# kk and W1 products as alternating 64-row matmuls of two sequences, in place of zero-padded 128-row ones

## The edit

The weights `w_kf` and `w_1` are held as 64 x 256 copies in both halves of the partitions, with no zeros. Each matmul reads the 64 rows of one parity, of the weights and of `hT`; the parity now alternates from one matmul to the next (`i % 2`), and the half of the outputs is `i // 2`. The bank of matmul `i`, the waits and the count of instructions are as they were; the readers of `hidT` follow the new order of `i`.

```diff
-        w_kf = wl[:, 640:1152].rearrange("p (a n) -> p a n", a=2)
-        w_1 = wl[:, 1152:1664].rearrange("p (a n) -> p a n", a=2)
+        w_kf = wl[:, 640:896]
+        w_1 = wl[:, 1152:1408]
...
+        def rows_of(par):
+
+            return slice(par * C, (par + 1) * C)
...
-                                         hidT[:, 2 * par + k, q * BANK:(q + 1) * BANK], start=k == 0, stop=k == 1)
+                                         hidT[:, 2 * k + par, q * BANK:(q + 1) * BANK], start=k == 0, stop=k == 1)
...
-                    pe.matmul(ps[:, i, :], w_kf[:, i // 2, i % 2 * P:(i % 2 + 1) * P],
-                              hT[:, q * BANK:(q + 1) * BANK], start=True, stop=True).then_inc(sem("kk_proj"), 1)
+                    pe.matmul(ps[:, i, :], w_kf[rows_of(i % 2), i // 2 * P:(i // 2 + 1) * P],
+                              hT[rows_of(i % 2), q * BANK:(q + 1) * BANK], start=True, stop=True)\
+                        .then_inc(sem("kk_proj"), 1)
...
-                                   bias=col(HID_B + i % 2)).then_inc(sem("hid_ready"), 1)
+                                   bias=col(HID_B + i // 2)).then_inc(sem("hid_ready"), 1)
...
-                                         hidT[:, i, q * BANK:(q + 1) * BANK], start=True, stop=True)
+                                         hidT[:, 2 * k + par, q * BANK:(q + 1) * BANK], start=True, stop=True)
...
-                    pe.matmul(ps[:, HID_BANKS[(4 * q + i) % 6], :], w_1[:, i // 2, i % 2 * P:(i % 2 + 1) * P],
-                              hT[:, q * BANK:(q + 1) * BANK], start=True, stop=True).then_inc(sem("hid_proj"), 1)
+                    pe.matmul(ps[:, HID_BANKS[(4 * q + i) % 6], :], w_1[rows_of(i % 2), i // 2 * P:(i // 2 + 1) * P],
+                              hT[rows_of(i % 2), q * BANK:(q + 1) * BANK], start=True, stop=True)\
+                        .then_inc(sem("hid_proj"), 1)
...
-                    last = pe.matmul(ps[:, t % 4, :], hidT[:, t % 2 * 2 + k, t // 2 * P:(t // 2 + 1) * P],
+                    last = pe.matmul(ps[:, t % 4, :], hidT[:, 2 * k + t % 2, t // 2 * P:(t // 2 + 1) * P],
...
-                sp.dma_start(w_kf[r, par, :], a[L + "Wk_ffn"]).then_inc(sem("wl_in"), 16)
-                sp.dma_start(w_1[r, par, :], a["L1_ffn_W1"]).then_inc(sem("wl_in"), 16)
+                sp.dma_start(w_kf[r, :], a[L + "Wk_ffn"]).then_inc(sem("wl_in"), 16)
+                sp.dma_start(w_1[r, :], a["L1_ffn_W1"]).then_inc(sem("wl_in"), 16)
```

## The computation

```python
# h: (32, 128, 64)
# recurrent block, second half; C = 64, HID = 256
h2 = _ln(x, g2, b2)
kk = jnp.square(jax.nn.relu(h2 @ Wk_ffn))              # Wk_ffn (64, 256)
x = x + jax.nn.sigmoid(h2 @ Wr_ffn) * (kk @ Wv_ffn)    # Wv_ffn (256, 64)
...
# expert block; E = 8
H = jax.nn.gelu(xf @ W1 + b1, approximate=False)       # W1 (64, 256)
probs = jax.nn.softmax((H @ Wg + bg) / TEMP, axis=-1)
assign = jnp.argmax(probs, axis=-1)
for e in range(Wd.shape[0]):
    y = H @ Wd[e] + bd[e]
    sel = (assign == e)[:, None]
    out = out + jnp.where(sel, probs[:, e:e + 1] * y, 0.0)
```

## Where the time went without the edit

| | |
|---|---|
| time, median of 3 runs | 982.55 us (982.03 to 987.8) |
| profiled execution, span | 982.4 us |
| TensorE matmul busy | 711.3 us (72%), 3718 instructions |
| TensorE weight load busy | 420.0 us (43%), 3749 instructions |
| VectorE busy | 750.8 us (76%) |
| ScalarE busy | 546.5 us (56%) |
| chain that ended last, by engine | PE 53%, VectorE 23%, GpSimd 10%, issue 8%, ScalarE 5% |
| of it, L1483 and L1379 | 2% and 1% in the page's own list of lines |

### One profiled run, no edit

How to read it: one execution, slowest core, us unless ns; L and a number is a source line. 1 busy time by engine, 2 the same in 40 slices (tenths; PEclk the granted TensorE clock), 3 DMA queues, 4 the chain that set the end, 5 groups by cost and what they waited for, 6 DMA issues and landing times.

```text
span 982.4 us, 12535 instructions
## 1 busy us (share of the span) xinstructions
PE 711.3 (72%) x3718; PEld 420.0 (43%) x3749; DVE 750.8 (76%) x1063; ACT 546.5 (56%) x1218; POOL 261.2 (27%) x282
## 2 busy tenths in 40 slices
PE   0243942999899994589999999999372412659996
PEld 0131432444344443366666667666252202324542
DVE  0225926888688888579999999999669899672898
ACT  0134804988688882288778778887232372435000
POOL 7777840000000001033544553554000130100000
PEclk9985965999999998699999999999685665788998
DMA  2232110000000000100000000000000000000000
GB/s 23 23 21 24 15 12 0 0 0 0 1 0 0 0 0 7 37 1 2 0 0 0 0 0 0 0 1 1 1 0 1 0 0 0 1 0 1 1 21 21
DMA packets 18316, 5.25 MB, mean 5 GB/s; under 512 B 16336, under 2 KB 17264, under 8 KB 18288
## 3 DMA queue, kind: packets, MB, share of 16 engines
q0 software_dynamic: 3072, 2.50, 2.9%
q1 hardware_dynamic: 15216, 2.41, 1.4%
HBM read 3.84 MB, written 1.05 MB: 5 GB/s over the span
## 4 chain that ended last, share of the span: by engine, by line
PE 53%; DVE 23%; POOL 10%; issue 8%; ACT 5%; DVEq 0%; DMA 0%; ACTq 0%; POOLq 0%
POOL R L1634 10%; PE ps L570 9%; PE ps L562 5%; PE ps L563 5%; PE ps L826 4%; PE ps L805 4%; PE ps L781 3%; PE ps L846 3%; DVE R L1455 3%; PE ps L638 2%; PE ps L1510 2%; DVE R L1451 2%; ACT R L939 2%; PE ps L1483 2%; PE ps L1379 1%
## 5 line engine op out<-in xcount | busy, mean ns | idle before, releaser
L526 DVE TENSOR_TENSOR R<-R 128x1024 f16<-128x1024 f32 x128 | 156.8, 1225 | 36.4 <-ACT R L497 33.9
L939 ACT ACTIVATE R<-ps,R 128x128 f32<-128x128 f32 x512 | 146.4, 381 | 13.8 <-PE ps L826 8.6
L570 PE MATMUL ps<-R,F 128*128 128x512 f16 x512 | 130.7, 379 | 2.5 <-DVE R L526 2.5
L497 ACT ACTIVATE R<-ps 128x1024 f32<-128x1024 f32 x128 | 129.3, 1022 | 0.0
L562 PE MATMUL ps<-R 128*128 128x512 f16 x256 | 98.1, 383 | 4.8 <-ACT R L497 3.7
L563 PE MATMUL ps<-R 128*128 128x512 f16 x256 | 98.0, 383 | 0.0
L805 PE MATMUL ps<-KZ,qs 128*128 128x512 f32 x256 | 92.2, 442 | 1.1 <-ACT R L939 1.1
L1017 DVE COPY R<-ps 128x512 f32<-128x512 f32 x128 | 87.5, 685 | 7.0 <-PE ps L826 6.1
L1007 DVE TENSOR_REDUCE R<-ps 128x4 f32<-128x512 f32 x128 | 87.2, 682 | 7.1 <-PE ps L807 4.3
L826 PE MATMUL ps<-ident,R 128*128 128x128 f32 x512 | 77.6, 274 | 9.1 <-DVE R L1017 7.2
L495 ACT ACTIVATE R<-ps 128x1024 f16<-128x1024 f32 x64 | 65.5, 1023 | 29.2 <-PE ps L563 28.8
(11 more groups left out here) (330 smaller groups left out, 1507.2 us busy)
## 6 DMA issues: line engine op xcount, KB each, us to landing
R<-L_tok_fourier_table_dram,idx POOLq DMA_INDIRECT x32, 3.2
R<-in_L_ffn_wq_dram SPq DMA_DIRECT2D x32, 1.0 KB
R<-n_L_tok_visit_table_dram,idx POOLq DMA_INDIRECT x32, 2.9
R<-in_L_tok_emb_table_dram,idx POOLq DMA_INDIRECT x32, 3.2
F<-in_L_ffn_Wd_dram SPq DMA_DIRECT2D x2, 256.0 KB
out_dram<-h SPq DMA_DIRECT2D x1, 512.0 KB, 3.3
R<-in_L_ffn_fc_w_dram SPq DMA_DIRECT2D x16, 1.0 KB
cols<-in_L_ffn_fc_b_dram SPq DMA_DIRECT2D x16, 0.1 KB
```

The source lines that it names most:

```text
L497: act.activation(e32[:, u, :].rearrange("p (b n) -> p b n", b=2), s_in, ACT.Exp, scale=1.0 / FSCALE ** 2, accum_out=racc[:, bass.ds(it * ( ...
L526: dve.tensor_tensor(el[:, u, :], e32[:, u, :], eh[:, u, :], ALU.subtract)\
L570: pe.matmul(ps[:, 2 * slot + c, :], F4[:, bass.ds(j, 1), C:3 * C].rearrange("p t c -> p (t c)"), part[:, u, c * BANK:(c + 1) * BANK], star ...
L939: last = act.activation(Pb[:, e, g * P:(g + 1) * P], ps[:, e, g * P:(g + 1) * P], ACT.Exp, bias=negmax[:, e, g:g + 1])
```

## A guess before measuring

The prediction took TensorE to bound both stages, with the Gelus becoming the expert stage's limit after the change. From 982.55 us it took 6.8 us (recurrent) and 4.8 us (expert), giving 971.0 us, range 969.0 to 978.0 us.

## Measured

Faster: a run takes 1.1% less time than it did.

The changed kernel takes 973.67 us (median of 4 runs, 970.68 to 976.55) against 982.62 us (median of 4, 982.03 to 987.8) before. The ratio is 0.9894, with a 95% interval of 0.9867 to 0.992: about 1% faster; by the medians 9 us, 0.9%. The profiled execution has a span of 969.8 us against 982.4 us.

The account below looks back on a forecast made before the run.

Parts of the forecast that it names:

- The step from columns to rows: Both stages: two 64-row matmuls overlap as column-sharing ones do, a pair at the price of one, about 1.8 us a quarter.
- Recurrent stage, 6.8 us forecast: Recurrent stage: four quarters give 7.2 us, less some 0.4 us of waiting for the last squares; TensorE still just leads.
- term of 1.8 us for each of four quarters: Recurrent stage: a quarter falls on TensorE from 5.5 us to about 3.7 us, 4 x 1.8 = 7.2 us in all.
- forecast at 0.4 us: Recurrent stage, end: the last squares are now waited for, which takes some 0.4 us off the gain.
- Expert stage, 4.8 us forecast: Expert stage: the last Gelu ends at about 902.7 us instead of 907.48 us, the first staying at 891.15 us.
- sixteen Gelus need about 11.5 us: Expert stage, ScalarE: sixteen Gelus at 0.69 us and small gaps need about 11.5 us.
- the Gelus would become the limit: Expert stage: the Gelus' about 11.5 us exceeds TensorE's 11.2 us, so they set the time.
- 11.2 us had been forecast for it: Expert stage, TensorE: W1 quarters and logits would need 4 x (1.8 + 1.0) = 11.2 us.
- All behind it moves up with it: Behind the expert stage: everything starts earlier by the full 4.8 us saved there.
- The sum: Whole kernel: 982.55 - 6.8 - 4.8 = 971.0 us.
- The way to slower: Both stages: row halves run in turn, 64 exposed weight loads of 0.2 us add 13 us, 995 us; slower by over 1%: 0.04.

## Looking back

### Why the prediction was right, and where its terms were off

The prediction was a gain of just over 1%, 971.0 us, with a range of 969.0 to 978.0 us; measured were 973.67 us against 982.62 us. That is 0.9% less by the medians; the ratio of all runs is 0.9894, 1.06% less, with an interval of 0.8% to 1.3%. The time lies in the range, and the mechanism is the one forecast; the sizes of both stages' terms were off, in opposite directions, so that the closeness of the sum (11.6 us forecast, 11.0 us in the trace behind the first changed product) owes something to luck.

**The main cause.** The time went because two 64-row matmuls, one on each half of TensorE's rows, run at the same time: the four products of a quarter of the columns take 1.92 us where the four zero-padded ones took 3.63 us. In the trace matmul records start every 0.43 us before, and in pairs, 7 ns apart, every 0.43 us after. It is shown by a kernel in which the Wk_ffn products were of 64 rows too but all read rows 0 to 63: its quarter took 3.63 us, its recurrent stage 25.92 us in place of 19.55 us with both halves at work, and the whole 983.7 us against 984.22 us for the padded kernel beside it. For the W1 products the same test is less clean, as TensorE ran at half its clock throughout: a quarter on one half took 7.12 us at a granted clock of 0.50, which halved, an estimate for full clock, is 3.56 us against 1.92 us. The fewer rows as such are worth nothing. With the Wk_ffn products alone in alternating halves the kernel took 976.34 us (ratio 0.9938), with the W1 products alone 977.1 us (0.9951), and the two gains add up to that of the whole.

**The step from columns to rows** held. The prediction read the overlap from matmuls that shared the array by columns (four 64-column ones in 1.87 us, four 32-column ones in 1.00 us) and took the same for rows. The Trainium skill, in TensorEngine Tiling (Array Packing), Key Properties, says that different tiles of the array can load weights and multiply in parallel. The traces agree: 3.63 us became 1.92 us, a factor of 1.9, with the records of two products starting 7 ns apart.

**Recurrent stage, 6.8 us forecast, 5.95 us measured.** The forecast had the stage right, TensorE leading and VectorE close behind. Its term of 1.8 us for each of four quarters was too large: they fell by 1.56, 1.51, 1.71 and 1.71 us, 6.5 us in place of 7.2 us, and the product by Wr_ffn, which follows the first quarter, rose by 0.20 us. The first quarter runs in part at a lower granted clock, before and after (0.91 over the first 8 us before, 0.94 over the first 6 us after); the rest is a price that the forecast left out, about 0.2 us when the shape of the products changes. It can be read before, where both of these products were 128 rows high and the second and third steps had no change of shape ahead of them:

```profile
846.76 3.80 PE ps L1379 x8
850.57 3.43 PE ps L646 x8
854.00 3.43 PE ps L1379 x8
```

With the Wk_ffn products of 64 rows all on rows 0 to 63, where nothing overlaps, the second and third of these steps took 3.63 us each. In the changed kernel the Wr_ffn product takes 3.63 us as well, and no quarter is below 1.92 us. The Trainium skill, in TensorEngine Tiling (Array Packing), Key Properties, says that a change of the tiling mode drains TensorE. The 0.2 us at these changes agrees with it, though no run here took a drain apart from the load of the first weights. The wait of the last forward product (by Wv_ffn) for VectorE's last squares, forecast at 0.4 us, cost 0.19 us at the wait and about as much again, since the last forward product no longer flows behind the one before it.

**Expert stage, 4.8 us forecast, 6.30 us measured.** The step "sixteen Gelus need about 11.5 us" was mis-sized. It took the duration of one, 0.69 us, for the distance between two. Once their inputs lie ready they start every 0.58 us, and all sixteen, with a wait of 0.49 us in their midst, took 9.96 us (883.69 to 893.65), where they had taken 16.33 us before (891.15 to 907.48). That the Gelus would become the limit held only for the last four of them, 2.41 us of the stage's 12.91 us. Up to there TensorE led. It was busy for 12.3 us, where 11.2 us had been forecast for it: a quarter took 1.92 us and not 1.8 us, and the first two took 4.37 us, as the granted clock was 0.55 in the first 1.6 us. The Trainium skill, in ScalarE: Activation LUTs, What ACT_TABLE_LOAD costs, has back-to-back activations overlap by about 93 ns; here it was 0.69 - 0.58 = 0.11 us.

**"All behind it moves up with it"** did not hold in full in the profiled execution. The sixteen small matmuls right behind the stage (32 records) took 4.90 us in place of 3.68 us, with a granted clock of 0.72 in place of 0.99, and gave back 1.22 us. This is not a fixed price of the change: without the alternation, with an expert stage as short (12.83 us), they took 3.67 us at 1.00; with W1 alone changed they took 4.49 us at 0.80, and with Wk_ffn alone 4.00 us at 0.90. What decides it stays open. The products by the expert weights behind them were slower too (9.08 us for sixteen records in place of 8.66 us), which cost nothing: VectorE's routing ran beside them and reached its first weighting of a product 5.91 us behind the small matmuls, where it had been 5.90 us, and from the small matmuls to the end it was 70.13 us in place of 70.11 us.

**The sum.** From the first Wk_ffn product to the end the trace shows 5.95 + 6.30 - 1.22 = 11.0 us saved, against 11.6 us forecast: two terms off in opposite directions (0.85 us less and 1.5 us more) and one not foreseen (1.22 us less). The medians differ by 9 us only. Profiled executions of the eight kernels reached the first Wk_ffn product, ahead of which they differ only in how two weight tiles are loaded, anywhere between 843.45 and 847.81 us; that scatter is wide enough for the difference between 9 and 11 us, and no run took it apart further.

**The way to slower** was that the two row halves run one after the other and the weight loads no longer hide behind the matmuls, 995 us. It did not happen, and even with one half alone the Wk_ffn quarter stayed at 3.63 us, so its weight loads remained hidden. What could have made the kernel slower was another thing, which the prediction did not see: with the W1 products all in one half the kernel took 1002.97 us, as TensorE stayed at the lower clock (granted clock 0.50) for the whole expert stage of 35.49 us.

**The alternation** named in the change was not needed for the overlap. With the four products of a quarter on the row halves in the order 0, 0, 1, 1, in place of 0, 1, 0, 1, a quarter took 1.93 to 2.07 us and the kernel 974.53 us (ratio 0.9911, interval 0.9876 to 0.9945), which cannot be told from the changed kernel. It helps at one place: the last forward product waits 0.19 us with it and 1.00 us without. With it VectorE begins on the first of its last two inputs at 859.74 us, 0.79 us before the quarter ends; without it both come at the end of the quarter, and VectorE begins at 863.05 us behind an end at 863.03 us.

### What to carry to other kernels

Where two groups of data lie in the two halves of the partitions, zero-padded weights pay for the full array twice: give each product its own 64 rows and its own bank, and the pairs overlap, here by a factor of 1.9. Then ask at once what the consumers can take, and size them by their distance when inputs lie ready (0.58 us here) and not by the duration of one (0.69 us); here the stage with one consumer engine was held up by it at its end, for 2.41 us, and the one with two was not. Read a change of 1% by stages of the trace, from where the change begins: the whole times of the changed kernel alone spread over 5.9 us (970.68 to 976.55 us), more than half of its effect.

### What the runs showed of the hardware that was not expected

- TensorE can stay at 1.2 GHz without ever being idle. With the sixteen W1 products all on rows 0 to 63 the granted clock was 0.50 for 35.5 us, in two kernels, while the engine was busy all the time and a quarter took 7.12 us; with the padded products, or with both halves at work, the same stage rose to full clock within about 2.5 us. The Wk_ffn products on one half did run at full clock: in the kernel with both products on one half the granted clock was 1.00 from 846 to 867 us, with the full-height product by Wr_ffn and the forward products between them. What the difference between these two stages is was not tried.
- Changing the shape of consecutive products costs time, at full clock: about 0.2 us into a product over all 128 columns of the array (3.63 us for four in place of 3.43 us), about 0.15 us into the 32-column logits (1.00 us for the first, 0.85 us for a second one behind it).
- TensorE does not keep to the order of the program across row halves: with the products on rows 0, 0, 1, 1 the third ran beside the first, and the quarter took 1.93 us.
- Gelus of 128 x 512 that find their inputs ready start every 0.58 us though each lasts 0.69 us.
